# Attention kernel on eight cores: other places for the boundary pieces in the table of side work

## The edit

The eight boundary pieces of a pair are given later due slots: the scores 205 to 217 slots into the pair where they had 90 to 126, the values 240 to 249 where they had 150 to 186. Their first slots and what they wait for stay. `SLACK` goes from 5 to 7, for all tasks. The table is otherwise built as before, so other pieces move with them; no engine's work is changed.

```diff
 PACE = [16 * kt if kt < 4 else 64 + 25 * (kt - 4) // 2 for kt in range(16)]
-SLACK = 5
+SLACK = 7
...
         for i in range(4):
-            out.append((("bS", 4 * p + i), 1, w + 20, w + 90 + 12 * i,
+            out.append((("bS", 4 * p + i), 1, w + 20, w + 205 + 4 * i,
                         [(("bS", 4 * p + i - 1), 1)] if i else []))
-            out.append((("bV", 4 * p + i), 1, w + 20, w + 150 + 12 * i,
+            out.append((("bV", 4 * p + i), 1, w + 20, w + 240 + 3 * i,
                         [(("bV", 4 * p + i - 1), 1)] if i else [(("bS", 4 * p + 3), 9)]))
```

## What the kernel has to compute

```python
def attn(x, Wq, bq, Wk, bk, Wv, bv):        # 16 heads of 64
    q, k, v = x @ Wq + bq, x @ Wk + bk, x @ Wv + bv    # split into heads
    q = q * cos_pos + rotate_half_interleaved(q) * sin_pos
    k = k * cos_pos + rotate_half_interleaved(k) * sin_pos
    probs = softmax(einsum('bhqd,bhkd->bhqk', q, k) / sqrt(64))
    return einsum('bhqk,bhkd->bhqd', probs, v)

def ffn(x, W_r, W_k, W_v, mu_r, mu_k):
    x_prev = concatenate([zeros, x[:, :-1, :]], axis=1)
    xr = mu_r * x + (1 - mu_r) * x_prev
    xk = mu_k * x + (1 - mu_k) * x_prev
    return sigmoid(xr @ W_r.T) * (square(relu(xk @ W_k.T)) @ W_v.T)   # transposes as in the einsums

x = layernorm(x + attn(x, ...))
x = layernorm(x + ffn(x, ...))
```

## Baseline

| | |
|---|---|
| measured time | 2697.93 us, median of 2 runs (2697.16 to 2698.71) |
| time of the profiled execution | 2692.27 us |
| its span, slowest core (core 7) | 2690.7 us |
| spans of the eight cores | 2660.5 to 2690.7 us |
| granted TensorE clock, mean | 0.966 on cores 0 to 3, 0.951 on cores 4 to 7 |
| TensorE busy | 2351.3 us (87%) |
| ScalarE busy | 2319.8 us (86%) |
| VectorE busy | 1040.7 us (39%) |
| exponentials of the scores | 2048, 2122.7 us busy |

### Profiler output for the unedited kernel

One profiled execution on the slowest core, in us unless ns is written; L12 is line 12 of the kernel. 1 busy time (PEld: TensorE's weight loads), 2 busy tenths in 40 slices (PEclk: granted clock), 3 DMA queues, 4 the chain that ended last, 5 costly groups with the idle time before them and its releaser, 6 DMA issues.

```text
span 2690.7 us, 74109 instructions; the slowest of 8 cores (2660.5 to 2690.7 us)
## 1 busy us (share of the span) xinstructions
PE 2351.3 (87%) x28696; PEld 1112.1 (41%) x28696; DVE 1040.7 (39%) x2190; ACT 2319.8 (86%) x2314; POOL 263.1 (10%) x267
## 2 busy tenths in 40 slices
PE   4789998999899989998999899989998877717777
PEld 2434443444344434443444344434443333313333
DVE  3543332433243324332433253325332111145665
ACT  3469889999999999999999999999999999914444
POOL 1111010100010001000100010001000000024310
PEclk9778889999999999999999999999999999958889
DMA  9964652222122212222223212211220500040201
GB/s 267 329 154 124 167 152 75 79 103 104 56 84 103 104 57 84 99 105 60 83 85 103 76 66 102 103 64 65 103 104 6 99 5 5 6 160 32 94 32 63
DMA packets 66563, 252.99 MB, mean 94 GB/s; under 512 B 7092, under 2 KB 23732, under 8 KB 47414
## 3 DMA queue, kind: packets, MB, share of 16 engines
q1 hardware_dynamic: 62342, 218.89, 23.4%
q0 software_dynamic: 3888, 29.36, 5.9%
HBM read 244.03 MB, written 33.56 MB: 103 GB/s over the span
## 4 chain that ended last, share of the span: by engine, by line
PE 57%; ACT 23%; issue 8%; DVE 5%; DMA 3%; DVEq 2%; ACTq 1%; SPq 1%; POOL 0%; POOLq 0%
ACT pt L692 21%; PE ps_s L610 16%; PE ps_x L629 11%; PE ps_g L430 8%; PE ps_g L442 8%; PE ps_g L509 7%; DMA pt<-xT 2%; PE ps_g L455 2%; DVE xk_sb L1299 1%; PE ps_m L1123 1%; PE ps_g L551 1%; PE ps_g L473 1%; DVE xr_sb L1296 1%; PE ps_t L1111 1%; DVE y_sb L1319 1%
## 5 line engine op out<-in xcount | busy, mean ns | idle before, releaser
L692 ACT ACTIVATE pt<-ps_s,mhat 128x1024 bf16<-128x1024 f32 x2048 | 2122.7, 1115 | 76.8 <-PE ps_s L610 69.5
L610 PE MATMUL ps_s<-qT,kT 64*64 64x512 bf16 x8192 | 847.7, 401 | 146.7 <-ACT pt L692 143.4
L629 PE MATMUL ps_x<-pt,v_sb 64*64 64x512 bf16 x4096 | 644.7, 384 | 1.0 <-ACT pt L692 1.0
L629 PE MATMUL ps_y<-pt,v_sb 64*64 64x512 bf16 x4096 | 635.6, 384 | 0.0
L610 PEld LDWEIGHTS ps_s<-qT,kT 64*64 64x64 bf16 x8192 | 263.2, 104 | 749.1 <-issue 695.9
L864 DVE TENSOR_TENSOR ssum<-ps_g,ssum 128x512 f32<-128x512 f32 x224 | 155.0, 692 | 444.2 <-PE ps_g L509 425.8
L430 PE MATMUL ps_g<-xt,w_sb 128*128 128x512 bf16 x1024 | 277.6, 399 | 52.4 <-ACT xt L681 45.1
L722 POOL TENSOR_TENSOR ksq<-kT 128x512 bf16<-128x512 bf16 x128 | 132.8, 1038 | 1601.1 <-DVE kT L775 1442.8
L442 PE MATMUL ps_g<-w_sb,xt 128*128 128x128 bf16 x4096 | 280.0, 224 | 7.2 <-DVE kpre L790 6.4
L629 PEld LDWEIGHTS ps_x<-pt,v_sb 64*64 64x64 bf16 x4096 | 238.1, 107 | 103.7 <-issue 13.4
L509 PE MATMUL ps_g<-pt,ones_sb 128*32 128x512 bf16 x4096 | 274.1, 388 | 0.0
(11 more groups left out here) (138 smaller groups left out, 1477.6 us busy)
## 6 DMA issues: line engine op xcount, KB each, us to landing
xt<-xT_spill SPq DMA_DIRECT2D x96, 1024.0 KB, 5.0
pt<-xT SPq DMA_DIRECT2D x16, 2048.0 KB, 15.4
cs_sb<-cs SPq DMA_DIRECT2D x128, 256.0 KB, 2.7
xt<-xT POOLq DMA_DIRECT2D x16, 1024.0 KB, 11.9
xT_spill<-xt SPq DMA_DIRECT2D x16, 1024.0 KB, 9.4
ctx_spill<-ctxn SPq DMA_DIRECT2D x32, 256.0 KB, 2.3
xo<-x_own SPq DMA_DIRECT2D x4, 2048.0 KB, 8.6
out<-y_sb SPq DMA_DIRECT2D x16, 512.0 KB, 2.9
```

What stands on the lines that cost most here:

```text
L610: r = pe.matmul(ps_s[n % 2][half * 64:half * 64 + 64, h * 512:(h + 1) * 512], kT[p % 2][h * 64:h * 64 + 64, c * 128 + half * 64:c * 128 + ...
L629: r = pe.matmul(acc[h * 64:h * 64 + 64, :], v_sb[p % 2][half * 64:half * 64 + 64, c * 128 + h * 64:c * 128 + h * 64 + 64], pt[half * 64:ha ...
L692: act.activation(pt[:, g % NR * 1024:(g % NR + 1) * 1024], ps_s[g % 2][:, :], AF.Exp, bias=mhat[:, g // WIN:g // WIN + 1], scale=0.125).th ...
```

## A guess before measuring

ScalarE was taken as the limit, with TensorE close behind: 2698 us less about 23 for six pairs, less about 7 for the first, plus two given back, made 2670 us, range 2653 to 2690.

## On the chip

The changed kernel took 2638.55 us, median of 11 runs (lowest 2634.33). Runs in which the cores of one die or both had a clearly lower granted clock (2785 and 2788 us of the changed kernel, up to 2915 us of the one before) count in the medians but not in the ratios. The two runs of before that the forecast started from (2697.16 and 2698.71 us) were not typical of it: of 25 further runs that count, 22 took 2666 to 2677 us and three 2697 to 2703 us.

A forecast was written before the change was run, and what follows sets the result against it.

The forecast's parts named there:

- the starting time: Whole kernel before the change: 2698 us, from which the forecast subtracted its gains.
- the gain of six pairs: Six pairs after the first that still carry projections: ScalarE loses the middle's waits, some 23 us in all.
- the gain of the first pair: First pair, TensorE setting the pace at clock 0.83: eight pieces moved out save some 6 to 8 us.
- 2 us were given back: Next pair's crowded start: pieces spilling into it cost two us of the gain.
- Limit and mechanism: Fourth pair: ScalarE limits at 264.68 of 271 us, TensorE 259.31; adjacent side pieces in the middle cost ScalarE time.
- The pair's end: Last 33 us of the fourth pair: TensorE works 24.93 us, leaving 8 us free for eight pieces of about 1.05 us.
- The gain of a pair: Middle of each of six pairs after the first: ScalarE's waits vanish, about 3.5 to 4 us a pair.
- the two worst stretches: Middle of the fourth pair: ScalarE lacks 2.24 and 2.10 us, with TensorE at 33.8 of 34 us.
- the rival: Pair's crowded end delays guard or last boundary values; ScalarE stalls 3 us or more at seven starts: about 2705 us, no separate chance.

The follow-up runs named there:

- the second comparison: The changed kernel again, unedited, beside the kernel before on one chip: 2642.93 us, ratio 0.9871 (0.9819 to 0.9923).

## Looking back

### Why the prediction was right in its direction and too small in size

The forecast was 2670 us, with a range of 2653 to 2690; 2638.55 us was measured. Its steps stand below one by one. By size, the starting time was 27 us too high, the gain of six pairs 10 us too small, the gain of the first pair 6 us too large, and 2 us were given back that weren't lost: 33 us too high together, against a miss of 31.

**The main cause.** Side pieces go into even slots, and an overdue one into the odd slot next to another piece. The kernel became faster because fewer of them stand in odd slots: 3 instead of 10 in each of pairs 2 to 7, the six middle pairs that carry projections. Those six pairs fell from 272.07 to 266.52 us on every core, 33 us in all. Seven pieces forced back into odd slots, with the change otherwise in place, brought the pair to 270.33 us and the kernel to 2666.45 us. The boundary pieces left in the middle of the pair, but with only 4 pieces in odd slots, gave 267.85 us a pair and 2640.68 us. The later due slots alone, also with 4 pieces in odd slots, gave 267.31 us a pair; the larger slack alone, with 9, gave 272.02 us, which is no gain. So the number of pieces in odd slots carries most of the gain, but it doesn't fix a pair's length: 9 and 10 came out alike, and two tables with 4 differ by 0.54 us. Which kinds of piece cost more, and in which places, no run tells apart.

**Limit and mechanism, ScalarE kept waiting by side pieces that stand together: right.** The forecast said that ScalarE sets the pace with TensorE close behind, that the middle of a pair is too full and its end has room, and that pieces next to each other make ScalarE wait. Slots with pieces follow each other every 1.31 us where ScalarE needs 1.04, and in a stretch as long as a pair (728 to 999 us of both kernels) the waits for scores were 5.2 us in 19 waits before and 0.8 us in 4 after:

```profile
ACT pt L692 <- PE ps_s L610: 5.2, 19, 0.6
```

```profile
ACT pt L692 <- PE ps_s L610: 0.8, 4, 0.2
```

**The pair's end, said to have 8 us of TensorE free for the eight boundary pieces: right.** All eight now stand there, in slots 206 to 248. TensorE's work in the last 33 us of the fourth pair went from 24.9 to 28.6 us, with ScalarE idle there for 0.8 us instead of 0.5. The table leaves 3 free even slots behind slot 205 where 10 were. That the boundary pieces are the ones moved isn't what counts, as the run that left them in the middle shows.

**The gain of a pair, put at 3.5 to 4 us: too small, 5.55 measured.** Two parts were missed. First, the forecast took only the two worst stretches as recoverable, but of 5.2 us of waits in a pair 4.4 went. Second, it counted ScalarE's idle time as the whole loss. A wait also costs busy time, the time covered by exponentials: one takes 1.11 us when it starts after a wait, but two in a row take 2.12 us together, so 0.1 us of the second lies within the first. Over the kernel the waits for scores fell from 214 to 48 and the busy time of the exponentials by 12.8 us (2122.7 to 2109.9): 12.8 / 166 = 77 ns a wait. By their starts and ends, 10.2 of the 12.8 us are more overlap (161.4 us in 1703 neighbouring exponentials that overlap before, 171.6 in 1877 after), and 2.6 come from exponentials 1.3 ns shorter on average, for which no run shows a reason. For a pair that is 15 x 0.077 = 1.2 us, and 4.4 + 1.2 = 5.6 us. The Trainium skill, ScalarE: Activation LUTs, section "What ACT_TABLE_LOAD costs", states that ACTIVATEs one behind the other overlap by about 93 ns; this trace agrees, with 95 ns on average before and 91 after. The sum over six pairs was 23 us and should have been 33.

**The first pair, put at 6 to 8 us for the pieces moved out of it, TensorE being its limit at a clock of 0.83: wrong, 0.6 us measured at a like clock.** On core 7 it went from 302.7 to 283.9 us, 18.8 us. But on cores 0 to 5 of the kernel before, with the clock at 0.97 to 0.99 over that pair, it took 275.4 to 283.6 us, 280.2 on average, and on the changed kernel's eight cores 272.9 to 287.1 us, 279.6 on average: at a like clock hardly any gain can be seen in it, though its pieces in odd slots fell from 7 to 1. Core 7's 18.8 us is mostly the clock (before, cores 6 and 7 took some 20 us longer than the other six), which stood at 0.81 to 0.82 from 185 to 389 us before and at 0.98 to 1.00 in nearly all of that stretch after. The forecast read a stretch at a low clock as the kernel's own. Two cores of the changed kernel had that low clock in another run (0.82 in the first 151 us, where the two programs are the same), so it comes with either. What takes back the gain in the first pair at full clock comes with the later due slots, but how isn't settled. With them ScalarE waits over 0.7 us for scores at slots 129, 138 or 189 of the first pair (up to 4.1 us at a time on core 4): at one of these at least on 23 of 24 cores, in two profiles of the changed kernel and one of the later due slots alone. It does so on none of the 24 cores profiled with the old due slots: the kernel before, the larger slack alone, and the boundary pieces left in the middle with few pieces in odd slots. This last, with 1 piece in an odd slot of the first pair as in the changed kernel, took 274.0 us there. In the 4.1 us, TensorE stopped for 3.5 us within a block of scores, and the trace names nothing that it waited for. No run was made for it.

**Two us given back for pieces that spill into the next pair, and the rival: neither came.** All boundary values still stand in their own pair (last at slot 248). The guard, the piece that the next pair's first exponential waits for, is at slot 242 where it was at 232, and on no core does a pair after the first start with a wait over 0.21 us. The rival had the guard late and 3 us lost at each start, 2705 us.

**The starting time, 2698 us: too high by 27, the largest part of the miss.** It came from two runs. The profiled execution beside them, at 2692 us, had two cores at the low clock in its first pair. Of 25 further runs of the kernel before, 22 took 2666 to 2677 us, with a median of 2670.6 on the chip with the most of them; three took 2697 to 2703 us, and in two of these, whose cores are on record, two cores had a mean clock of 0.94 against 0.97 in a typical one. Subtracting 28 us from 2698 gave 2670; the pairs' 33 us from 2671 gives 2638, and 2638.55 and, in the second comparison, 2642.93 were measured. The first ratio of 0.981 rests on five runs of before, three of them at 2697 to 2701 us; the pairs alone are worth about 33 / 2671 = 1.2%, near the 0.987 of the second comparison.

### What to carry to other kernels

Where two engines are nearly even, look first at which pieces of side work stand together, and not only at how much of it there is: here the work stayed the same and 33 us went. Count the slots that exceed the pacing engine's time, and weigh each by a wait plus the lost overlap; the count alone gave a pair's length here to within about 0.8 us. Judge a schedule by a unit that repeats (here a pair, equal to within 1.0 us on eight cores), with stretches at another granted clock taken out, before a total is forecast from it. A larger tolerance for lateness is worth what it takes out of the odd slots: 5 to 7 took out one piece of ten and brought nothing; with the later due slots it took out one of four and brought 0.8 us a pair.

### What was not expected of the hardware

- An ACTIVATE of 128x1024 takes 1.11 us alone and about 1.04 us in a row, so over this kernel each wait avoided gave back 77 ns more than its idle time, some 60 of them overlap.
- A single side piece beside another mostly costs 0.8 to 0.95 us of ScalarE's time in a pair, though the wait at one exponential is only 0.2 us. Probably the pieces' own excess of 0.27 us a slot and the values made up behind them both come through the two score buffers; the rows above show both waits, but no run separates them.
- The granted clock can stand at 0.81 to 0.82 for over 200 us on two cores of eight while TensorE is busy for the whole of it, and cost the first pair some 20 us. It isn't a mixture of full and half speed: in that stretch back-to-back matmuls of the V projections start about every 66 ns, where they start every 56 ns at a granted clock of 1.00.
